# Seven shared tiles behind instead of six, two row buffers, a reordered last round, and value products of 96 columns with ScalarE and VectorE picking the heads

### Which function is being tuned?

```python
h = concat([tokenize(x), txt], axis=1)                 # (32, 48, 256)
h = h + attention(layernorm(h))                        # 16 heads of 16, 48 keys at most
xf = layernorm(h)
h_shared = gelu(xf @ shared_w1 + shared_b1) @ shared_w2 + shared_b2
routing = softmax(xf @ router_w + router_b)            # 8 experts
sel_w, sel_idx = top_k(routing, 2); sel_w /= sum(sel_w) + 1e-9
residual = sum_e combine[:, e] * (gelu(xf @ exp_w1[e] + exp_b1[e]) @ exp_w2[e] + exp_b2[e])
out = h + h_shared + residual
```

### What does the change do?

- The shared network has 5 tiles ahead of the sorted ones and 7 behind (FIRST is 5); which token tiles are combined behind which shared tile changes with it.
- The row buffer `xs` has two halves with a semaphore each. A load waits for the transpose of the tile two before it, not one before. Stores follow loads 5 tiles apart instead of 4.
- Value products: one matmul of 96 columns takes the probabilities of two neighbouring heads, 32 per unit where there were 64 of 48. Each head's values were kept in a copy with zeros for the other; now one copy holds both, so each output row exists for both heads. ScalarE writes the odd head's columns, masked and with the bias, to `o_odd`; VectorE adds the even head's columns, masked, into `o_t` (`select`). Value products wait for the `select` of the unit before.
- Last round: the router's logits, exponentials and slots and the choice of experts move a unit or two later, the previous round's output products move earlier (two tiles at unit 1, one at unit 2), ranks are taken after the units and before the second tile's layer 1, four scatters move behind the last product of probabilities.

```diff
--- before.py
+++ after.py
@@ -47,7 +47,7 @@
 ALL_TILES = TILES + SLOT_TILES
-FIRST = 6
+FIRST = 5
@@ -192,7 +192,7 @@
-        xs = sb("xs", [P, D])
+        xs = sb("xs", [P, 2, D])
         raw = sb("raw", [P, SPLIT])
@@ -204,7 +204,8 @@
             pr = sb_middle("pr", [P, 2, THIRDS, QUAD, KPAD])
-            v = sb_middle("v", [P, 2, PAIR, R_IMG // 2, D])
+            v = sb_middle("v", [P, 2, R_IMG // 2, D])
+            o_odd = sb_middle("o_odd", [P, 2, QUAD * SEQ])
         hp = sb("hp", [P, FF])
@@ -253,7 +254,7 @@
-        GROUPS = ([0], [1, 2], [3, 4], [5, 6, 7], [8, 9], [10, 11])
+        GROUPS = ([], [0, 1], [2, 3, 4], [5, 6, 7], [8, 9], [10], [11])
         RANK_AT = 64
@@ -347,11 +348,11 @@
-            def load(t, table, row, first=False):
-
-                if not first:
-                    sp.wait_ge(S["x_tr"], t)
-                sp.dma_start(xs[:], table[bass.ds(row, 1)].rearrange("o p d -> (o p) d")).then_inc(S["xs_loaded"], 16)
+            def load(t, b, table, row):
+
+                reach(sp, S["x_tr"], t - 1)
+                sp.dma_start(xs[:, b], table[bass.ds(row, 1)].rearrange("o p d -> (o p) d"))\
+                    .then_inc((S["xs0_loaded"], S["xs1_loaded"])[b], 16)
@@ -367,25 +368,27 @@
             sp.wait_ge(S["xf_stored"], 16 * 2)
-            load(0, own_t, 0, first=True)
-            with sp.Fori(1, FIRST) as t:
-                load(t, own_t, t)
+            for t in range(FIRST):
+                load(t, t % 2, own_t, t)
             for i in range(2, ROUNDS):
...
+            AHEAD = 5
             sp.wait_ge(S["tables_ready"], 1)
             sp.wait_ge(S["scattered"], 16 * TOP * TILES)
-            for n in range(4):
-                load(FIRST + n, rows_t, sorted_row(n))
-            with sp.Fori(4, SLOT_TILES) as n:
-                load(FIRST + n, rows_t, sorted_row(n))
-                store(n - 4)
+            for n in range(AHEAD):
+                load(FIRST + n, (FIRST + n) % 2, rows_t, sorted_row(n))
+            assert (SLOT_TILES - AHEAD) % 2 == 0
+            with sp.Fori(0, (SLOT_TILES - AHEAD) // 2) as pair:
+                for c in range(2):
+                    n = 2 * pair + AHEAD + c
+                    load(FIRST + n, (FIRST + AHEAD + c) % 2, rows_t, sorted_row(n))
+                    store(n - AHEAD)
             sp.wait_ge(S["xf_stored"], 16 * ROUNDS)
-            for n in range(4):
-                load(SORTED + n, own_t, FIRST + n)
-                store(SLOT_TILES - 4 + n)
-            for n in range(4, TILES - FIRST):
-                load(SORTED + n, own_t, FIRST + n)
+            for n in range(TILES - FIRST):
+                load(SORTED + n, (SORTED + n) % 2, own_t, FIRST + n)
+                if n < AHEAD:
+                    store(SLOT_TILES - AHEAD + n)
             for n, j in enumerate(COMBINED):
@@ -398,7 +401,6 @@
             g.memset(one8[:], 1.0).then_inc(S["fill_set"], 1)
-            g.memset(v[:], 0.0).then_inc(S["v_zeroed"], 1)
             g.memset(xn_t[:, :, :, SEQ:], 0.0).then_inc(S["fill_set"], 1)
@@ -552,17 +554,15 @@
             multiply(UNITS * last + 1)
-            scatter(0, 0, 2)
             multiply(UNITS * last + 2)
-            scatter(0, 2, 4)
             multiply(UNITS * last + 3)
+            scatter(0, 0, 4)
             tail_root(last - 1)
...
                 keep(last - 1, n)
-            scatter(1, 0, 2)
             tail_root(last)
-            scatter(1, 2, EACH)
+            scatter(1, 0, EACH)
             for n in range(R_TILES):
@@ -651,12 +651,9 @@
                 act.wait_ge(S["v_mm"], 2 * i + n + 1)
-                act.wait_ge(S["v_zeroed"], 1)
                 reach(act, S["av"], UNITS * (i - 1))
-                for c in range(PAIR):
-                    s.copy(v[:, i % 2, c, 2 * n:2 * n + 2, :].rearrange("p b (r a d) -> p (b r) a d", a=PAIR, d=HS)[:, :, c],
-                           side("V", n, 2 * D).rearrange("p (r a d) -> p r a d", a=PAIR, d=HS)[:, :, c])\
-                        .then_inc(S["v_put"], 1)
+                s.copy(v[:, i % 2, 2 * n:2 * n + 2, :].rearrange("p b c -> p (b c)"), side("V", n, 2 * D))\
+                    .then_inc(S["v_put"], 1)
@@ -670,18 +667,14 @@
-            def heads_out(n):
-
-                i, u = divmod(n, UNITS)
-                k, g = divmod(u, 2)
+            def odd_heads(n):
+
+                k = n % UNITS // 2
                 act.wait_ge(S["av"], n + 1)
-                reach(act, S["wo_mm"], R_TILES * (i - 1))
-                o2 = ps[:, 4:6, :].rearrange("p e (a x) -> p (e a) x", a=2)
-                for dst, at_q, n_q in (
-                        (o_t[:, i % 2, k, 0, 4 * IMG_TOK * g:4 * IMG_TOK * (g + 1)], 0, IMG_TOK),
-                        (o_t[:, i % 2, k, 1 + g, :], IMG_TOK, TXT_TOK)):
-                    s.activation(dst.rearrange("p (b q) -> p b q", b=QUAD), o2[:, :, at_q:at_q + n_q], ACT.Identity,
-                                 bias=vcols[:, 10 + k:11 + k]).then_inc(S["o_put"], 1)
+                reach(act, S["o_put"], 2 * (n - 1))
+                s.activation(o_odd[:, n % 2].rearrange("p (b q) -> p b q", b=QUAD),
+                             ps[:, 4:6, :].rearrange("p e (a x) -> p (e a) x", a=2)[:, :, SEQ:2 * SEQ], ACT.Identity,
+                             bias=vcols[:, 10 + k:11 + k], scale=parity[:, 1:2]).then_inc(S["odd_put"], 1)
@@ -710,13 +703,13 @@
                     put(n)
-                    heads_out(n)
+                    odd_heads(n)
                     if after and u == 0:
...
                         turned(2)
-                    if i > 1 and u == (1 if after else 0):
+                    if i > 1 and u == 1:
                         router_exp(i - 2)
@@ -758,8 +751,8 @@
             x_evac(1)
+            router_exp(ROUNDS - 1)
             gelu(0)
-            router_exp(ROUNDS - 1)
             with act.Fori(1, ALL_TILES - 1) as t:
@@ -872,6 +865,23 @@
                 e.reciprocal(rs[:, b], sm[:, b]).then_inc(S["recip"], 1)
+
+            def select(n):
+
+                if n < 0:
+                    return
+                i, u = divmod(n, UNITS)
+                k, g = divmod(u, 2)
+                dve.wait_ge(S["odd_put"], n + 1)
+                reach(dve, S["wo_mm"], R_TILES * (i - 1))
+                even = ps[:, 4:6, :].rearrange("p e (a x) -> p (e a) x", a=2)
+                odd = o_odd[:, n % 2].rearrange("p (b q) -> p b q", b=QUAD)
+                for dst, at_q, n_q in (
+                        (o_t[:, i % 2, k, 0, 4 * IMG_TOK * g:4 * IMG_TOK * (g + 1)], 0, IMG_TOK),
+                        (o_t[:, i % 2, k, 1 + g, :], IMG_TOK, TXT_TOK)):
+                    e.scalar_tensor_tensor(
+                        dst.rearrange("p (b q) -> p b q", b=QUAD), even[:, :, at_q:at_q + n_q], parity[:, 0:1],
+                        odd[:, :, at_q:at_q + n_q], ALU.mult, ALU.add).then_inc(S["o_put"], 1)
@@ -979,6 +989,7 @@
                         shift(n + 1)
+                    select(n - 1)
                     if after and u == 0:
@@ -991,17 +1002,18 @@
                         embed(3)
-                    if i > 1 and u == (1 if after else 0):
+                    if i > 1 and u == 1:
                         router_logits(i - 2)
-                    if not after and u == 0:
+                    if not after and u == 1:
                         slots(0)
...
                         tail_spread(i - 1)
-                    if i > 1 and u == (2 if after else 1):
+                    if i > 1 and u == (2 if after else 3):
                         choose(i - 2)
-                        gates(i - 2)
+                        if after:
+                            gates(i - 2)
                     if before and after and u == 3:
@@ -1136,6 +1148,7 @@
                 residual(last - 1, n)
+            select(UNITS * ROUNDS - 1)
             tail_spread(last - 1)
@@ -1143,6 +1156,7 @@
             tail_spread(last)
+            gates(last - 2)
             tail_normalise(last)
@@ -1153,8 +1167,8 @@
             bias1(1)
+            x_evac(2)
             slots(last)
-            x_evac(2)
             h_evac(0)
@@ -1391,19 +1405,18 @@
                 if u == 0:
-                    pe.wait_ge(S["v_put"], 4 * (i + 1))
+                    pe.wait_ge(S["v_put"], 2 * (i + 1))
                 if n == 0:
...
                 for c in range(2):
-                    for e in range(PAIR):
-                        for r in range(4):
-                            for b in range(2):
-                                keys = slice(KPAD * b, KPAD * b + SEQ)
-                                last = t_.matmul(ps[32 * r:32 * (r + 1), 4 + b, 256 * c:256 * c + SEQ],
-                                                 v[keys, i % 2, e, 2 * g + c, P * k + 32 * r:P * k + 32 * (r + 1)],
-                                                 p_t[keys, n % 2, c, :].rearrange("p (t j q) -> p j t q", t=THIRDS, j=HALF)
-                                                 [:, PAIR * r + e], start=e == 0, stop=e == PAIR - 1)
```

(64 more changed lines are left out.)

### What did one profiled run look like?

One profiled execution on the slowest core, in us unless ns is written; L12 is line 12 of the kernel. 1 busy time (PEld: TensorE's weight loads), 2 busy tenths in 40 slices (PEclk: granted clock), 3 DMA queues, 4 the chain that ended last, 5 costly groups with the idle time before them and its releaser, 6 DMA issues.

```text
span 498.0 us, 14970 instructions
## 1 busy us (share of the span) xinstructions
PE 436.2 (88%) x5020; PEld 375.7 (75%) x5021; DVE 281.1 (56%) x744; ACT 282.5 (57%) x477; POOL 266.9 (54%) x284
## 2 busy tenths in 40 slices
PE   2585878897987776999999999999999999999992
PEld 2454657576766665998989888898889999999982
DVE  4608457596486576866545445455444554546774
ACT  1121453444343245487667777787767877777850
POOL 5206334356063485898679798687972460001771
PEclk9797999797797797999999999999999999999998
DMA  8405634353251036444364643646544121111443
GB/s 256 154 3 198 225 110 142 117 173 119 92 197 37 22 107 221 145 132 141 125 203 146 202 168 129 222 109 225 168 127 144 67 42 42 42 37 47 131 143 107
DMA packets 41850, 64.95 MB, mean 130 GB/s; under 512 B 4753, under 2 KB 33041, under 8 KB 41809
## 3 DMA queue, kind: packets, MB, share of 16 engines
q0 software_dynamic: 9664, 33.82, 21.1%
q1 hardware_dynamic: 30720, 30.03, 18.5%
q10 hardware_dynamic: 1424, 0.51, 0.5%
HBM read 41.41 MB, written 22.94 MB: 129 GB/s over the span
## 4 chain that ended last, share of the span: by engine, by line
PE 63%; issue 10%; POOL 9%; DVE 8%; DMA 6%; ACT 2%; POOLq 0%; SPq 0%; DVEq 0%; ACTq 0%
PE ps L1484 40%; PE ps L1513 6%; POOL raw L597 4%; DMA xs<-rows 4%; PE ps L1278 4%; PE ps L1244 2%; PE ps L1293 2%; PE ps L1372 2%; PE ps L1475 2%; POOL rows L513 1%; DVE lg L863 1%; PE ps L1403 1%; PE ps L1310 1%; POOL pr L494 1%; DMA raw<-ys,home_i 1%
## 5 line engine op out<-in xcount | busy, mean ns | idle before, releaser
L1484 PE MATMUL ps<-ring,h_hi 128*128 (+1 forms) x672 | 131.3, 288 | 2.3 <-issue 2.2
L1484 PE MATMUL ps<-ring,x_hi 128*128 (+1 forms) x344 | 121.1, 413 | 3.5 <-DVE x_lo L1078 2.0
L1484 PEld LDWEIGHTS ps<-ring,h_hi 128*128 128x128 f32 x672 | 106.1, 188 | 3.6 <-issue 3.5
L428 POOL TENSOR_TENSOR ring<-raw,ring 128x1024 fp32r<-128x1024 f32 x40 | 95.8, 2394 | 3.0
L1484 PE MATMUL ps<-ring,h_lo 128*128 (+1 forms) x336 | 94.6, 282 | 0.0
L742 ACT CAST h_hi<-ps 128x512 fp32r<-128x512 f32 x84 | 45.2, 590 | 70.5 <-PE ps L1513 70.4
L1088 DVE TENSOR_TENSOR hp<-ps,b1s 128x512 f32<-128x512 f32 x86 | 55.3, 685 | 46.3 <-PE ps L1484 44.7
L1484 PEld LDWEIGHTS ps<-ring,x_hi 128*128 128x128 f32 x344 | 66.2, 193 | 18.0 <-issue 3.8
L1484 PE MATMUL ps<-ring,x_lo 128*128 (+1 forms) x172 | 69.2, 402 | 0.0
L1484 PEld LDWEIGHTS ps<-ring,h_lo 128*128 128x128 f32 x336 | 63.8, 190 | 0.0
L1096 DVE TENSOR_TENSOR h_lo<-ps,h_hi 128x512 fp32r<-128x512 f32 x84 | 54.0, 684 | 16.5 <-ACT h_hi L742 16.4
(11 more groups left out here) (148 smaller groups left out, 604.8 us busy)
## 6 DMA issues: line engine op xcount, KB each, us to landing
raw<-in_exp_w POOLq DMA_DIRECT2D x16, 1024.0 KB, 6.0
rows<-zero SPq DMA_DIRECT2D x24, 512.0 KB, 4.2
raw<-in_shared_w POOLq DMA_DIRECT2D x4, 1024.0 KB, 6.1
b1s<-in_exp_b POOLq DMA_DIRECT2D x8, 512.0 KB, 7.2
xs<-rows SPq DMA_DIRECT2D x31, 128.0 KB
ys<-y SPq DMA_DIRECT2D x31, 128.0 KB, 1.7
px<-in_patches SPq DMA_DIRECT2D x4, 384.0 KB, 6.2
own<-xf SPq DMA_DIRECT2D x4, 384.0 KB, 4.0
```

Of the source, the lines that this page charges most:

```text
L428: g.tensor_tensor(dst(SPLIT), piece, dst(0).bitcast(F32), ALU.subtract).then_inc(S["w_lo"], 1)
L1484: ins = t_.matmul(dst, x_part[:, k, :], w_part, start=(k, c) == (0, 0), stop=(k, c) == (chunks - 1, 2))
```

### What were the times without the change?

| what | value |
|---|---|
| median of 3 runs | 500.25 us (499.7 to 504.09) |
| the profiled execution | 499.97 us, span 498.0 us |
| busy: TensorE, VectorE, ScalarE, GpSimd | 88%, 56%, 57%, 54% |
| granted TensorE clock, mean | 0.94 |
| 143 to 176 us: TensorE busy, clock | 26.70 of 33 us, 0.79 |
| 176 to 203 us: TensorE busy, clock | 20.70 of 27 us, 0.87 |
| 243 to 450 us: TensorE busy, clock | 204.80 of 207 us, 1.00 |
| one row tile on TensorE: one starts at 264.26, the next at 271.02 us | 6.76 to 6.77 us |
| row loads on the chain, at 250.04, 292.61, 354.55 us | 6.92, 6.62, 6.41 us |
| VectorE waits for the rank of the third round, at 191.19 us | 3.66 us |
| one VectorE addition of PSUM and SBUF, 128x256 | 425 ns |
| ScalarE, heads out of one unit | 0.57 us for two instructions |
| one indirect transfer on GpSimd, issue to issue | 1.25 to 1.27 us |

### Did it help?

The changed kernel takes 480.45 us, the kernel before 500.77 us in the same comparison (median of 4 runs each). The profiled execution took 480.79 us, its span is 479.0 us. Some executions of a kernel are over 1.5% longer, at a lower granted clock; the ratios leave them out, the medians count them.

The account below looks back on a forecast made before the run. The prediction took a chain through the engines to bound attention, TensorE the expert layers at 6.77 us per row tile, and the last row gathers the end. Gains of 10.3 us off 500.25 gave 490.0 us, range 483.0 to 496.0.

Parts of the forecast that it names:

- Early rounds: Rounds 0 to 2: shorter value products against two added VectorE operations, mostly in idle time; zero, give or take 3 us.
- Last round and passage: Last round: router work later 2 us, output products in waits 3, ranking before the second tile 2, minus 1; sum 6.
- Row tiles: Expert row tiles: row loads on the chain three times cost 0.5 to 0.9 us each; two buffers remove 1.5 us.
- Tail: Kernel's end: gathers start 6.8 us sooner relative to TensorE's end, which then sets the end; 2.8 us gained.

### Why was the forecast half the gain?

The forecast was 490.0 us (483.0 to 496.0), from four terms that were added up. The kernel took 480.45 us. The term most wrong is the row tiles': 1.5 us forecast, 4.6 in the traces.

**Main cause.** The new order of the last round's units, with the changed passage behind it, carries about half of the outcome. With that order alone undone in the changed kernel it took 489.1 us, a ratio to the kernel before of 0.9795 (0.9737 to 0.9852) against 0.9589 (0.9513 to 0.9665): about 10 us, give or take 5. In the traces 8.5 us of it lie in one stretch, from the last round's first transposes to the first row tile: 28.9 us against 20.4. Part of it is TensorE's level: granted clock 0.71 against 0.92, the same matmuls busy 4.2 us longer. The order is not worth that by itself: put alone into the kernel before it gave 0.3% (ratio 0.9969, 0.9926 to 1.0012). Smaller parts, read from the traces of kernels with one part undone: the seventh shared tile behind 3.7 us (485.4 us without it), the second row buffer 2.5 us ahead of the fourth row tile (486.2 us without it), the value products about 1 us up to the fourth row tile, which can't be told from the scatter in the kernel's time (482.8 us without them, intervals overlapping).

**Early rounds: zero, and nothing speaks against it.** The step said that what TensorE gains from 96-column products is met by VectorE's two operations. One unit's products fell from 0.81 to 0.56 us at full clock. The last round began between 145.1 and 150.0 us in three kernels with the old products and between 145.8 and 152.2 us in seven with the new ones, so the 2.6 us between the two profiled executions are within the scatter, and so would be a gain or loss of 2 us.

**Last round and passage: 6 us forecast, 8.4 in the traces.** The mechanisms were those named: the router logits' 5.36 us wait ahead of the denominators went, the output products filled gaps, and the rank ahead of the second tile's layer took away 3.66 us of VectorE's waiting. What the forecast had no term for is the clock: the last round's granted clock rose from 0.74 to 0.92. Of the router's place one run tells: with the router's work alone put back into the first unit the changed kernel took 4.1 us longer up to the fourth row tile, where the whole old order took 8.5. The last round gave 5.5 us (5 forecast), the passage 2.9 us net (1 forecast), after 1.9 us were lost at the fourth tile, where TensorE waits 1.61 us for the low part of its input behind VectorE's tables:

```profile
193.99 0.47 PE L1499 MATMUL ps<-ring,x_hi 128*128 128x512 f32 x1 [1.61 <-DVE x_lo L1090]
```

The forecast took 1 us off for scatters that move behind the last probabilities and for sorted rows that are needed a tile sooner. This loss is another: TensorE waits for VectorE there, and with six shared tiles ahead in place of five the same wait is 1.77 us.

The parts don't add up as a sum takes them to. In the kernel before, the order alone gained 6.4 us in its stretch and lost 3.1 in the passage behind it. VectorE waited 1.72 and 2.44 us for the roots that GpSimd takes for the normalisation, where it had waited 0.24 and 1.93; in the changed kernel, with its other order of scatters and roots, it waits 0.24 and 0.36.

**Row tiles: 1.5 us forecast, 4.6 in the traces. The step that failed.** The term was sized from the three row loads that stood on the chain, and for those it was right: their three periods are 0.74, 0.44 and 0.23 us over 6.77. But the 38 periods of the loop held 5.1 us of waits before, and 0.6 after; the sum of the periods would have said so. Three others are 1.01, 0.94 and 0.91 us over, and in each TensorE waits 0.57 to 0.73 us ahead of a layer 2 product for nothing that the profile names. One of each kind, in the kernel before:

```profile
236.06 0.38 PE L1484 MATMUL ps<-ring,h_hi 128*128 x1 [0.73 <-issue]
...
257.01 0.44 PE L1475 MATMUL ps<-ident,xs 128*128 128x128 f32 x2 [0.57 <-DMA xs<-rows]
```

The forecast counted nothing for the second kind, 2.9 us, and the changed kernel has none of it. Which part of the change ended it is open: one such wait is left with six shared tiles ahead and one with a single row buffer. The step also missed that ScalarE's row conversion ran behind a 1.28 us table load each time, in the kernel before:

```profile
250.01 1.28 ACT L736 ACT_TABLE_LOAD   x1
...
251.30 0.37 ACT L736 CAST x_hi<-ps 128x256 fp32r<-128x256 f32 x1
```

Moving one router exponential ahead of the first Gelu took two table loads per tile away, some 106 us of ScalarE's time. That alone bought nothing: with the table loads brought back the changed kernel took 479.3 us. With one row buffer and no table loads the waits were 1.6 us, with both as before 4.7 to 5.1.

**Tail: 2.8 us forecast, 3.4 in the traces.** The gathers left the end, as forecast. The last combine ends 1.5 us behind TensorE instead of 4.3, which is the forecast's 2.8 us. The other 0.6 are two things without a term: from the last combine to the end it is 3.7 us instead of 5.0, and TensorE's own last tiles grew by 0.7.

Together 6 + 1.5 + 2.8 became 8.4 + 4.6 + 3.4 = 16.4 us. The two traces differ by 19.0; the other 2.6 lie ahead of the last round, within the scatter. The medians differ by 20.3, with an interval of about 4 us to either side, so up to 4 us of the outcome are not assigned.

**Open.** Why the old order costs 28.9 us in the changed kernel and 25.9 in the kernel before (about 2.5 us of it is output products at the lower clock); how 4.4 us divide among output products, choice, scatters and rank, once the router's place has its 4.1; what TensorE waits for ahead of those layer 2 products, and which pairing ended the loop's waits.

### What carries over to other kernels?

Size a pipeline's waits by summing its periods against the undisturbed one, not by the pieces that the chain happens to name. A gain in one stretch is kept only if the engines behind it are free earlier too: look at what the moved work now stands in front of, here GpSimd's roots behind its scatters. Loads and stores in one queue wait for each other, so a later load needs a store that follows it less far behind: here with late loads stores 5 tiles behind cost 33.9 us in the loop, and stores 4 behind 1.6.

### What did the runs show of the hardware?

- Twelve output matmuls took 2.83 us at the high level and 4.46 to 5.42 us where the granted clock was down for a part or all of them; in the changed kernel the stretch from 163.4 to 168.0 us shows 0.63. The wait right ahead doesn't decide it: after 1.20 us of waiting they took 4.46 us there and 2.83 us, at a granted clock of 1.00, with the router's work back in the first unit.
- A lower level isn't always paid for: 1.6 us less for those matmuls, with the old value products, were followed by 1.43 us of waiting for VectorE.
- ScalarE loads tables twice per pass of a loop, or never, by which function ran last before the loop: 280.8 against 170.6 us busy for one line moved, 85 loads against 2.
- Stores of 128 KB landed in 1.7 us in the median in the kernel before and the changed one, with 4.2 and 5.9 us at most. In the kernel with late row loads it was 2.0 and 10.0 us; why one took 10.0 isn't shown.
